# Two transformer layers on eight cores: an order of pieces rewritten, and the high queries signalled by halves

## The chip, the cores and the metric

The program runs on the eight cores of one Trainium2 chip. Every core does the same work on its own 2 of 16 sequences, and no core talks to another. The metric is the device time in microseconds of the slowest core, 153.91 as the median of 3 runs.

## The reference, cut to what matters

```python
def layer0(x, ctx):                       # post-norm, biases, LayerNorm
    x = layernorm(x + mha(x, x, x)); x = layernorm(x + mha(x, ctx, ctx))
    return layernorm(x + moe(x))          # 8 experts, top 2, relu
def layer1(x, ctx):                       # pre-norm, RMSNorm, masks
    h = x + mha(rms(x), rms(x), rms(x), mask_self)
    h = h + mha(rms(h), ctx, ctx, mask_cross)
    hn = rms(h)
    return h + shared_expert(hn) + moe(hn)   # 8 experts, top 2, silu, and one shared
# x: 16 x 128 x 128; 16 heads of 8; experts 128 -> 512 -> 128; all f32
out = layer1(layer0(x, ctx), ctx)
```

Every expert is computed for every token, and the gates weight its output.

## The kernel before, in words

A core holds two sequences, b = 0 and 1, of 128 tokens of 128 features. There are four attentions, "stages" st = 0 to 3 (self and cross of layer 0, self and cross of layer 1), and a mixture of experts after stage 1 (l = 0, experts x = 0 to 7) and after stage 3 (l = 1, x = 0 to 8). The work is cut into pieces named `piece.b.st.index`, and a string `ORDER` lists all of them once. Each engine walks through the whole string and issues the pieces that are its own, so the string fixes the order of each engine's queue; semaphores fix what waits for what between engines.

An attention of one sequence goes like this. TensorE projects keys and values (`kproj`) and queries (`qproj`). ScalarE copies the high part of the keys (`kh`) and of the queries (`qh`, then the full ones, `qf`); VectorE takes the rest of the keys (`ab`, L769 or L765) and the values (`va`, L790). The keys are spread over heads by 0-or-1 columns: by VectorE and GpSimd (`ka` L780, `kc` L1065). The high queries are spread likewise by two VectorE instructions (`qa`, L795), the low ones by GpSimd (`ql`, L1073 and L1077), and the keys once more by GpSimd (`kb`, L1089). TensorE makes the first scores in four pieces (`s1`, L429 and L430; g = 0 to 3), of which VectorE takes row maxima (`mx`, L801); VectorE negates them (`nm`, L809 or L813), TensorE transposes them (`nt`, L454), ScalarE and VectorE copy them into the query operand (`sc`, `sd`). The second scores (`s2`, L482 to L487) then come out shifted, ScalarE takes their exponentials (`ex`, L680), and TensorE multiplies by the values (`av`, L498). Both copy out (`ot0`, `ot1`), TensorE transposes to tokens (`tk0`, `tk1`), VectorE normalises (`nr`, L853 and L857), TensorE transposes back (`hb`), ScalarE copies (`at`), TensorE projects (`op`), VectorE adds the residual and takes moments (`rs`), GpSimd takes the power of -1/2 (`pw`), VectorE scales (`yn`), TensorE transposes (`fm`, L526), ScalarE copies (`ns`, L698). Stages 0 and 1 belong to layer 0, stages 2 and 3 to layer 1.

An expert is a hidden product (`h`, L545), its activation (`hr`, in layer 1 also `hs`), the output product (`y`, L565) and its weighted sum into X (`ad`, L1005). `masks` (L927 to L943) turns the masks into numbers on VectorE. `w0` to `w3` are products of zeros (L355, bf16, 128x512) that write banks nobody has yet filled; `w1` has three of them and waits for `ab`.

In the first piece of the first scores TensorE waits for keys, values and the high queries of its stage; the last of the two VectorE instructions of `qa` signals. At the end SyncE waits for the sums of b = 0, issues its 64 KB store, waits for those of b = 1, and issues its store.

Of the kernel before, what the change touches and what calls it, by code (L numbers as in the profile page):

```python
# [98 lines left out]
s2.1.0.0 rs.0.0 pw.0.0 nt.1.0.1 sd.1.0.1 kh.0.1 ex.1.0.0 yn.0.0 ab.0.1 sc.1.0.1 s2.1.0.1 va.0.1
ex.1.0.1 av.1.0.0 s2.1.0.2 kc.0.1 fm.0.0 ns.0.0 s2.1.0.3 av.1.0.1 ot0.1.0 qproj.0.1 ex.1.0.2  # L100
ex.1.0.3 av.1.0.2 av.1.0.3 qh.0.1 ot1.1.0 kb.0.1 w1.0.1 tk0.1.0 tk1.1.0 qa.0.1 s1.0.1.0 s1.0.1.1
nr.1.0 s1.0.1.2 mx.0.1.0 hb.1.0 qf.0.1 mx.0.1.1 kproj.1.1 at.1.0 op.1.0 mx.0.1.2 nm.0.1.0
s1.0.1.3 w3.1.0 nt.0.1.0 w2.0.1 kh.1.1 rs.1.0 sd.0.1.0 ql.0.1 af.0.0 mx.0.1.3 pw.1.0 sc.0.1.0
# [12 lines left out]
ad.0.0.6 ad.0.0.7 j1.0.0 pw.0.2 b2.1.0 h.1.0.2 ad.1.0.0 xb.1.0 y.1.0.1 h.1.0.3 j2.0.0 hr.1.0.2
pw.0.3 yn.0.2 ad.1.0.1 hr.1.0.3 y.1.0.2 fm.0.2 ns.0.2 h.1.0.4 hr.1.0.4 qproj.0.2 qh.0.2 kproj.0.2
h.1.0.5 kh.0.2 y.1.0.3 ad.1.0.2 qa.0.2 y.1.0.4 ab.0.2 h.1.0.6 ad.1.0.3 ka.0.2 hr.1.0.5 va.0.2
y.1.0.5 kc.0.2 ad.1.0.4 ad.1.0.5 s1.0.2.0 s1.0.2.1 mx.0.2.0 h.1.0.7 mx.0.2.1 nm.0.2.0 hr.1.0.6
s1.0.2.2 qf.0.2 s1.0.2.3 mx.0.2.2 nt.0.2.0 y.1.0.6 hr.1.0.7 y.1.0.7 mx.0.2.3 sd.0.2.0 nm.0.2.1  # L120
sc.0.2.0 ql.0.2 ad.1.0.6 nt.0.2.1 ad.1.0.7 kb.0.2 s2.0.2.0 sc.0.2.1 j1.1.0 pw.1.2 ex.0.2.0
# [6 lines left out]
s1.0.3.0 s1.0.3.1 sc.1.2.1 sd.1.2.1 s1.0.3.2 mx.0.3.0 mx.0.3.1 nm.0.3.0 kb.0.3 ql.0.3 mx.0.3.2  # L128
s2.1.2.2 s1.0.3.3 s2.1.2.3 nt.0.3.0 mx.0.3.3 mz.1.2 sd.0.3.0 ex.1.2.2 ex.1.2.3 av.1.2.1 nm.0.3.1
cw.1.2 av.1.2.2 av.1.2.3 sc.0.3.0 ot1.1.2 ot0.1.2 nt.0.3.1 s2.0.3.0 sc.0.3.1 tk0.1.2 tk1.1.2  # L130
s2.0.3.1 kproj.1.3 sd.0.3.1 ex.0.3.0 nr.1.2 hb.1.2 s2.0.3.2 ex.0.3.1 at.1.2 op.1.2 rs.1.2 kh.1.3
ex.0.3.2 pw.1.4 s2.0.3.3 mz.0.3 cw.0.3 yn.1.3 ex.0.3.3 av.0.3.0 av.0.3.1 av.0.3.2 ot0.0.3
av.0.3.3 fm.1.3 tk0.0.3 ot1.0.3 tk1.0.3 ns.1.3 qproj.1.3 ab.1.3 kc.1.3 nr.0.3 qh.1.3 qf.1.3
va.1.3 hb.0.3 at.0.3 op.0.3 qa.1.3 w1.1.3 s1.1.3.0 rs.0.3 pw.0.5 mx.1.3.0 yn.0.4 s1.1.3.1
s1.1.3.2 mx.1.3.1 fm.0.4 s1.1.3.3 kb.1.3 ns.0.4 nm.1.3.0 ql.1.3 lg.0.1 nt.1.3.0 h.0.1.0 mx.1.3.2
sc.1.3.0 mx.1.3.3 hr.0.1.0 sd.1.3.0 nm.1.3.1 h.0.1.1 s2.1.3.0 ex.1.3.0 nt.1.3.1 sc.1.3.1 s2.1.3.1
hs.0.1.0 h.0.1.2 rank.0.1 y.0.1.0 hr.0.1.1 sd.1.3.1 s2.1.3.2 le.0.1 ex.1.3.1 s2.1.3.3 mz.1.3
ad.0.1.0 ex.1.3.2 av.1.3.0 av.1.3.1 av.1.3.2 hs.0.1.1 gates.0.1 ex.1.3.3 hr.0.1.2 ot0.1.3
av.1.3.3 h.0.1.3 cw.1.3 hs.0.1.2 tk0.1.3 ot1.1.3 tk1.1.3 y.0.1.1 h.0.1.4 nr.1.3 hb.1.3 hr.0.1.3
at.1.3 y.0.1.2 hs.0.1.3 ad.0.1.1 hr.0.1.4 op.1.3 ad.0.1.2 y.0.1.3 hs.0.1.4 h.0.1.5 ad.0.1.3  # L140
y.0.1.4 hr.0.1.5 h.0.1.6 rs.1.3 hs.0.1.5 pw.1.5 yn.1.4 fm.1.4 h.0.1.7 ns.1.4 lg.1.1 ad.0.1.4
h.1.1.0 h.1.1.1 hr.1.1.0 y.0.1.5 rank.1.1 hs.1.1.0 hr.0.1.6 hs.0.1.6 hr.1.1.1 le.1.1 y.1.1.0
hs.1.1.1 h.1.1.2 hr.0.1.7 gates.1.1 hr.1.1.2 h.0.1.8 h.1.1.3 hs.1.1.2 y.1.1.1 ad.0.1.5 hr.1.1.3
ad.1.1.0 y.1.1.2 hs.1.1.3 ad.1.1.1 h.1.1.4 hs.0.1.7 hr.1.1.4 y.0.1.6 y.1.1.3 ad.1.1.2 h.1.1.5
hs.1.1.4 hr.1.1.5 hr.0.1.8 y.1.1.4 hs.1.1.5 h.1.1.6 ad.1.1.3 hr.1.1.6 hs.1.1.6 h.1.1.7 y.1.1.5
# [1064 lines left out]
```

## Time and profile before

| | |
|---|---|
| runs | 154.57, 153.91, 153.0 us; median 153.91 |
| profiled execution | 153.11 us, of which 151.3 are the span of the slowest core (core 5) |
| spans of the eight cores | 150.0 to 151.3 us |
| busy, share of the span | TensorE 93%, VectorE 68%, ScalarE 49%, GpSimd 33% |
| chain that ended last | TensorE 75%, VectorE 16%, issue 3%, DMA 2% |
| granted TensorE clock | 1.000 on all cores |

The profile shows one execution. A line of its timeline is the start of a run of like instructions, the time from the first start to the last end, the engine, the line of the kernel, the operation with its operands, and the count; in brackets stands the idle time of the engine just ahead of it and what ended it. Ends of matmuls are modelled and overlap the next start; the step from start to start is what a matmul costs TensorE.

### The profile page before, as it was taken

The page shows a single profiled execution, that of the slowest core. Times are in us where ns is not written, and L with a number is a line of the kernel's source. Part 1 is how long each engine was busy: PE and PEld are TensorE (multiplying, and loading weights), DVE is VectorE, ACT ScalarE, POOL GpSimd, SP SyncE. Part 2 cuts the span into 40 slices and gives each one's busy share as a digit, 9 for nine tenths or more (in the row PEclk, how much of TensorE's full clock was granted, in tenths as well). Part 3 has the DMA queues.
Part 4 walks back from the last instruction along what each step waited for, and adds up shares of the span by engine and source line. Part 5 has one row for each costly group of instructions (what it writes and reads, how often), then busy time and mean ns, then how long its engine had stood idle before and what let it go on. Part 6 is the DMA issues. An engine that isn't in the chain of part 4 may idle for free.

```text
span 151.3 us, 3380 instructions; the slowest of 8 cores (150.0 to 151.3 us)
## 1 busy us (share of the span) xinstructions
...
## 2 busy tenths in 40 slices
...
DMA packets 7088, 12.16 MB, mean 80 GB/s; under 512 B 920, under 2 KB 2080, under 8 KB 7072
## 3 DMA queue, kind: packets, MB, share of 16 engines
...
q8 instruction: 10, 0.16, 0.5%
...
## 4 chain that ended last, share of the span: by engine, by line
PE 75%; DVE 16%; issue 3%; DMA 2%; ACT 1%; POOL 1%; DVEq 0%; POOLq 0%
PE SC L545 21%; PE TB L565 10%; PE OB L565 9%; DVE MX L801 6%; PE SC L485 4%; PE SC L487 3%; PE OB L498 3%; PE SC L430 3%; DMA XF<-x_feat 2%; PE SC L355 2%; PE TB L512 2%; PE SC L498 2%; PE TB L406 2%; PE SC L482 1%; PE OB L526 1%
## 5 line engine op out<-in xcount | busy, mean ns | idle before, releaser
L680 ACT ACTIVATE PT<-SC 128x512 f32<-128x512 f32 x32 | 18.7, 597 | 10.3 <-PE SC L487 9.8
L1108 POOL TENSOR_TENSOR RD<-RE,EXPN 128x1 f32<-128x1 f32 x12 | 6.6, 551 | 50.2 <-DVE RE L874 25.3
L717 ACT ACTIVATE HT<-SC,CV 128x128 f32<-128x128 f32 x64 | 18.2, 367 | 9.5 <-PE SC L545 8.6
L485 PE MATMUL SC<-QA,A 128*128 128x256 f32 x64 | 20.6, 346 | 0.6 <-DVE QB L827 0.6
L722 ACT ACTIVATE HT<-SC 128x512 f32<-128x512 f32 x18 | 10.4, 597 | 17.0 <-PE SC L545 10.7
L545 PE MATMUL SC<-XT,W1b 128*128 128x128 f32 x144 | 18.4, 276 | 0.0
L801 DVE TENSOR_REDUCE MX<-SC 128x4 f32<-128x512 f32 x24 | 16.1, 686 | 2.8 <-PE SC L430 2.4
L545 PEld LDWEIGHTS SC<-XT,W1b 128*128 128x128 f32 x144 | 17.1, 192 | 0.2 <-issue 0.2
L545 PE MATMUL SC<-XT,W1a 128*128 128x128 f32 x128 | 17.2, 279 | 0.0
L988 DVE SCALAR_TENSOR_TENSOR HT<-HT,SC 128x512 f32<-128x512 f32 x18 | 12.1, 684 | 7.4 <-ACT HT L722 7.2
L487 PE MATMUL SC<-QB,KB 128*128 128x256 f32 x64 | 16.4, 281 | 0.0
L545 PEld LDWEIGHTS SC<-XT,W1a 128*128 128x128 f32 x128 | 15.5, 192 | 0.7 <-issue 0.4
L1065 POOL TENSOR_SCALAR A<-AB,CV 128x256 fp32r<-128x256 f32 x24 | 11.5, 493 | 13.8 <-DVE AB L769 9.7
L485 PEld LDWEIGHTS SC<-QA,A 128*128 128x128 f32 x64 | 12.4, 194 | 2.4 <-issue 1.5
L487 PEld LDWEIGHTS SC<-QB,KB 128*128 128x128 f32 x64 | 12.1, 190 | 0.4
L430 PE MATMUL SC<-A,QA 128*128 128x512 f32 x24 | 12.1, 536 | 0.2 <-issue 0.2
L1089 POOL TENSOR_SCALAR KB<-A 64x512 fp32r<-64x512 f32 x16 | 10.0, 622 | 2.4 <-DVE A L780 1.3
L565 PE MATMUL TB<-W2b,HT 128*128 128x128 f32 x80 | 10.6, 275 | 0.0
L795 DVE TENSOR_SCALAR QA<-QH,CV 128x256 fp32r<-128x256 f32 x16 | 7.2, 489 | 4.0 <-ACT QH L664 2.1
L565 PEld LDWEIGHTS TB<-W2b,HT 128*128 128x128 f32 x80 | 9.7, 192 | 0.0
L698 ACT ACTIVATE XT<-OB,CV 128x128 f32<-128x128 f32 x10 | 4.1, 406 | 9.7 <-PE OB L526 9.7
L565 PE MATMUL TB<-W2a,HT 128*128 128x128 f32 x64 | 8.5, 275 | 0.0
...
## 6 DMA issues: line engine op xcount, KB each, us to landing
...
```

Source lines behind the costliest of these rows:

```text
L430: pe.matmul(o[:], QA[b][:, a, j, :], A[b][:, a], start=st < 2, stop=True, skip_group_check=True).then_inc(s1[b], 1)
L485: pe.matmul(half, A[b][:, a, 2 * c2 + cc, :], QA[b][:, a], start=st < 2, stop=False, skip_group_check=True)
L487: i = pe.matmul(half, KB[b][:, a, 2 * c2 + cc, :], QB[b][:, a], start=False, stop=True, skip_group_check=True)
L545: i = pe.matmul(SC[x % 2][b][:, c * S:(c + 1) * S], W1[l][:, e, c * 128:(c + 1) * 128], XT[(1, 4)[l]][b][:], start=True, stop=True)
L565: i = pe.matmul(y_bank(b, x), HT[x % 2][b][:, c, :], W2[l][:, e, c, :], start=c == 0, stop=c == HC - 1, skip_group_check=True)
L680: act.activation(PT[b][:, u, :], s2_bank(b, u)[:], ACT.Exp, scale=SCALE).then_inc(ex[b], 1)
L717: i = act.activation(HT[x % 2][b][:, c, :], SC[x % 2][b][:, c * S:(c + 1) * S], ACT.Relu, bias=B1[:, e, c:c + 1])
L722: act.activation(HT[x % 2][b][:].rearrange("p c t -> p (c t)"), SC[x % 2][b][:], ACT.Tanh, scale=0.5).then_inc(th[b], 1)
L801: dve.tensor_reduce(MX[b][:, a, j, :], s1_bank(b, g)[:].rearrange("p (c k) -> p c k", c=CS), AX.X, ALU.max).then_inc(mx[b], 1)
L988: dve.scalar_tensor_tensor(HT[x % 2][b][:].rearrange("p c t -> p (c t)"), HT[x % 2][b][:].rearrange("p c t -> p (c t)"), 1.0, SC[x % 2][b] ...
L1065: i = pool.tensor_scalar(A[b][:, :, c, :], AB[b][:], col(CM + c), 1.0, ALU.mult, ALU.mult)
L1089: pool.tensor_scalar(KB[b][0:HALF, h].rearrange("p c t -> p (c t)"), A[b][hi_rows(h), h].rearrange("p c t -> p (c t)"), 1.0, 1.0, ALU.mult ...
```

## The change

Three things are done, and nothing of the arithmetic differs.

1. Each of the two VectorE instructions of `qa` signals, and TensorE waits for the first at g = 0 and for the second at g = 1.
2. One piece is added, `w1.1.2`: three products of zeros on TensorE after the `ab` of sequence 1 in stage 2, ahead of its first scores.
3. The string `ORDER` is a new one. Engine by engine, what moves most:
 - VectorE: in stage 0 of b = 0 `ab va qa ka` for `va ab ka qa`; `mx.1.0.2` ahead of `nr.0.0`; `mx.1.1.1` ahead of `ot0.0.1` and `mx.1.1.2` ahead of `nr.0.1`; `masks` from the middle of the first experts to ahead of `rank.0.0`; `va ab ka qa` for `qa ab ka va` in stage 2 of b = 0; in stage 2 of b = 1 `ka` ahead of `qa`, with `ab.0.3` following at once; `nm.1.2.1 va.0.3 qa.0.3` for `qa.0.3 va.0.3 nm.1.2.1`.
 - TensorE: `qproj.1.0` ahead of `s1.0.0.0`; `w1.1.1` ahead of `s2.0.1.2`; `av.0.1.0` behind `s1.1.1.1`, both now ahead of `av.0.1.1`; `s1.0.2.0` ahead of `y.1.0.5`; `nt.1.2.1` ahead of `s2.1.2.1`, `s2.1.2.2` ahead of `s1.0.3.2`, `av.1.2.0` from behind `s2.1.2.1` to behind `mz.1.2`; the last two outputs of b = 0, `y.0.1.7` and `y.0.1.8`, later, so that `y.0.1.8` is TensorE's last piece.
 - ScalarE: `ns.1.0` ahead of `ex.0.1.0` and `qh.1.1` ahead of `ex.0.1.1`; `qf.1.2` ahead of `kh.0.3` and `at.0.2`; `sc.1.2.1` ahead of `ex.1.2.0`; the identity copy `ib.0` from ahead of the first experts to the second stage.
 - GpSimd: `ql` ahead of `kb` in most stages, `x0.0` ahead of `kb.1.0`.

```diff
...
-kproj.0.0 kh.0.0 va.0.0 ab.0.0 qproj.0.0 kproj.1.0 qh.0.0 ka.0.0 kc.0.0 qf.0.0 w0.0.0 qa.0.0
...
-ot0.0.0 s1.1.0.1 ot1.0.0 s1.1.0.2 mx.1.0.1 x0.0 tk0.0.0 nm.1.0.0 tk1.0.0 kproj.0.1 nr.0.0 ql.1.0
-nt.1.0.0 w2.1.0 s1.1.0.3 mx.1.0.2 hb.0.0 sc.1.0.0 sd.1.0.0 at.0.0 mx.1.0.3 w3.0.0 nm.1.0.1 op.0.0
...
-s2.0.1.0 yn.1.0 fm.1.0 nm.0.1.1 s2.0.1.1 ab.1.1 nt.0.1.1 ex.0.1.0 ns.1.0 sc.0.1.1 ex.0.1.1
-av.0.1.0 qproj.1.1 sd.0.1.1 s2.0.1.2 s2.0.1.3 va.1.1 qh.1.1 w1.1.1 qa.1.1 kc.1.1 s1.1.1.0
-ex.0.1.2 mx.1.1.0 av.0.1.1 av.0.1.2 ot0.0.1 ex.0.1.3 av.0.1.3 s1.1.1.1 tk0.0.1 ot1.0.1 qf.1.1
-mx.1.1.1 nm.1.1.0 tk1.0.1 kb.1.1 s1.1.1.2 nr.0.1 nt.1.1.0 ql.1.1 mx.1.1.2 w2.1.1 s1.1.1.3 hb.0.1
...
-ad.0.0.3 af.1.1 masks.0 y.0.0.5 ns.1.1 ad.0.0.4 h.0.0.7 hr.0.0.6 hr.0.0.7 lg.1.0 rank.1.0
...
-qa.1.2 ka.1.2 rs.0.2 s1.1.2.0 mx.1.2.0 s1.1.2.1 s1.1.2.2 ql.1.2 s1.1.2.3 pw.0.4 mx.1.2.1 yn.0.3
-fm.0.3 nm.1.2.0 mx.1.2.2 ab.0.3 nt.1.2.0 kb.1.2 sd.1.2.0 ns.0.3 sc.1.2.0 qproj.0.3 mx.1.2.3
-qh.0.3 qa.0.3 va.0.3 qf.0.3 s2.1.2.0 nm.1.2.1 ex.1.2.0 s2.1.2.1 av.1.2.0 nt.1.2.1 kc.0.3 ex.1.2.1
...
-hs.1.1.7 ad.0.1.7 y.1.1.7 hs.1.1.8 y.1.1.8 ad.0.1.8 ad.1.1.7 ad.1.1.8
...
+kproj.0.0 kh.0.0 ab.0.0 qproj.0.0 kc.0.0 va.0.0 qh.0.0 kproj.1.0 qa.0.0 qf.0.0 ka.0.0 kh.1.0
...
+kproj.0.1 mx.1.0.2 nt.1.0.0 nr.0.0 sc.1.0.0 s1.1.0.3 w2.1.0 sd.1.0.0 hb.0.0 at.0.0 w3.0.0 op.0.0
...
+pw.1.0 mx.0.1.3 yn.1.0 s2.0.1.0 nm.0.1.1 fm.1.0 ns.1.0 s2.0.1.1 nt.0.1.1 ab.1.1 qproj.1.1 w1.1.1
+ex.0.1.0 sd.0.1.1 va.1.1 sc.0.1.1 qh.1.1 qa.1.1 s2.0.1.2 ex.0.1.1 kc.1.1 s2.0.1.3 qf.1.1 s1.1.1.0
+ex.0.1.2 s1.1.1.1 mx.1.1.0 av.0.1.0 av.0.1.1 ex.0.1.3 av.0.1.2 mx.1.1.1 ql.1.1 av.0.1.3 ot1.0.1
+ot0.0.1 s1.1.1.2 tk0.0.1 kb.1.1 tk1.0.1 nm.1.1.0 mx.1.1.2 nt.1.1.0 nr.0.1 ib.0 sc.1.1.0 w2.1.1
...
+af.0.1 masks.0 ns.0.1 ex.1.1.2 h.0.0.0 ex.1.1.3 hr.0.0.0 lg.0.0 h.0.0.1 av.1.1.2 av.1.1.3
...
+kc.1.2 qa.1.2 hb.0.2 ql.1.2 at.0.2 ab.0.3 op.0.2 rs.0.2 w1.1.2 pw.0.4 s1.1.2.0 mx.1.2.0 kb.1.2
...
+mx.1.2.2 sd.1.2.0 qh.0.3 qf.0.3 mx.1.2.3 kc.0.3 nm.1.2.1 s2.1.2.0 va.0.3 nt.1.2.1 s2.1.2.1 qa.0.3
...
+ad.1.1.6 hs.0.1.8 hr.1.1.8 hs.1.1.8 ad.1.1.7 y.1.1.8 y.0.1.8 ad.1.1.8 ad.0.1.7 ad.0.1.8
...
                     pe.wait_ge(kc[b], st + 1)
-                    pe.wait_ge(qa[b], st + 1)
+                    pe.wait_ge(qa[b], 2 * st + 1)
...
+                if g == 1:
+
+                    pe.wait_ge(qa[b], 2 * st + 2)
...
             def queries_hi(b, st):
                 dve.wait_ge(qh[b], st + 1)
                 for j in range(JS):
-                    i = dve.tensor_scalar(QA[b][:, :, j, :], QH[b][:], col(QM + j), None, ALU.mult)
-                i.then_inc(qa[b], 1)
+                    dve.tensor_scalar(QA[b][:, :, j, :], QH[b][:], col(QM + j), None, ALU.mult)\
+                        .then_inc(qa[b], 1)
...
```

## Rows read from the trace of the kernel before

**Rows 1.** Spans of the cores.

```profile
core 1: 150.0 us, clock 1.000
...
core 5: 151.3 us, clock 1.000
```

**Rows 2.** Timeline, TensorE: the first scores on core 1, then on core 5.

```profile
7.69 0.71 PE L430 MATMUL SC<-A,QA 128*128 128x512 f32 x2 [1.00 <-DVE QA L795]
...
8.94 0.81 PE L430 MATMUL SC<-A,QA 128*128 128x512 f32 x2
```

**Rows 3.** Stages: window, length, busy of PE, PEld, DVE, ACT, POOL, clock, DMA.

```profile
50.00:60.00 10.00, 10.00 (x92) 10.00 (x92) 6.39 (x26) 6.78 (x25) 1.60 (x3) 1.00 0.01 2
...
80.00:90.00 10.00, 7.90 (x72) 5.44 (x72) 8.12 (x27) 4.27 (x12) 4.92 (x10) 1.00 0.00 0
```

**Rows 4.** Timeline of core 5, start: VectorE, then TensorE.

```profile
5.73 0.29 DVE L790 COPY VA<-SC 128x128 f32<-128x128 f32 x1
...
6.09 0.71 DVE L765 SCALAR_TENSOR_TENSOR AB<-SC,CV,AB 64x128 fp32r<-64x128 f32 x2
...
7.61 0.82 DVE L795 TENSOR_SCALAR QA<-QH,CV 128x256 fp32r<-128x256 f32 x2
...
9.59 0.60 PE L406 MATMUL TB<-XF,WA 128*128 128x128 f32 x4
```

**Rows 5.** Timeline, TensorE: mask products of `s1.0.2.2` and `s1.0.2.3`.

```profile
75.35 0.38 PE L429 MATMUL OB<-MA,IDB 128*128 128x512 bf16 x1
...
75.81 0.39 PE L429 MATMUL SC<-MA,IDB 128*128 128x512 bf16 x1
```

**Rows 6.** Timeline, end of stage 0: VectorE `mx.1.0.2`, TensorE `w3.0.0`.

```profile
18.36 0.68 DVE L801 TENSOR_REDUCE MX<-OB 128x4 f32<-128x512 f32 x1
...
18.96 0.81 PE L355 MATMUL TB<-WARM 128*128 128x512 bf16 x3
```

**Rows 7.** Timeline, stage 1: ScalarE, TensorE, VectorE.

```profile
30.79 0.60 ACT L680 ACTIVATE PT<-SC 128x512 f32<-128x512 f32 x1 [1.46 <-PE SC L487]
...
31.42 0.46 ACT L698 ACTIVATE XT<-OB,CV 128x128 f32<-128x128 f32 x1
...
34.59 0.47 PE L430 MATMUL SC<-A,QA 128*128 128x512 f32 x1 [0.16 <-issue]
...
36.30 0.69 DVE L801 TENSOR_REDUCE MX<-SC 128x4 f32<-128x512 f32 x1 [0.18 <-PE SC L430]
...
37.03 0.69 DVE L809 TENSOR_SCALAR NM<-MX 128x8 fp32r<-128x8 f32 x1
```

**Rows 8.** Timeline, VectorE: first ranking. Then the window that `masks` fills.

```profile
44.45 0.17 DVE L953 TENSOR_TENSOR LG<-TB,RV 128x8 f32<-128x8 f32 x1 [2.44 <-PE TB L530]
...
54.29:57.05 2.76, 2.76 (x27) 2.76 (x26) 2.66 (x10) 1.92 (x7) 0.95 (x2) 1.00 0.00 0
```

**Rows 9.** Timeline, stages 2 and 3: VectorE, GpSimd, TensorE.

```profile
85.73 0.84 DVE L795 TENSOR_SCALAR QA<-QH,CV 128x256 fp32r<-128x256 f32 x2
...
86.50 1.29 DVE L780 TENSOR_SCALAR A<-AB,CV 128x256 fp32r<-128x256 f32 x2
...
90.78 0.59 DVE L769 TENSOR_TENSOR AB<-SC,AB 64x128 fp32r<-64x128 f32 x2
...
93.67 0.46 DVE L813 TENSOR_SCALAR NM<-MX,MF 128x8 fp32r<-128x8 f32 x1
...
85.81 1.11 POOL L1065 TENSOR_SCALAR A<-AB,CV 128x256 fp32r<-128x256 f32 x2 [3.25 <-DVE AB L769]
...
87.84 0.39 PE L429 MATMUL SC<-MA,IDB 128*128 128x512 bf16 x1 [1.20 <-DVE A L780]
...
94.35 0.38 PE L429 MATMUL SC<-MA,IDB 128*128 128x512 bf16 x1
...
94.80 0.39 PE L429 MATMUL SC<-MA,IDB 128*128 128x512 bf16 x1
```

**Rows 10.** The two stores of the result on the SyncE queue.

```profile
L346 SPq DMA_DIRECT2D out<-X x2: 343/346/348, 147.9 to 149.3; - x2
```

More of the change, by code:

```diff
@@ L98 @@
-nt.1.0.0 w2.1.0 s1.1.0.3 mx.1.0.2 hb.0.0 sc.1.0.0 sd.1.0.0 at.0.0 mx.1.0.3 w3.0.0 nm.1.0.1 op.0.0
[L99 to L103, printed above, removed]
@@ L116 @@
[L116 to L121, printed above, removed]
@@ L128 @@
[L128 to L145, printed above, removed]
@@ L146 @@
-ad.1.1.4 hr.1.1.7 y.0.1.7 y.1.1.6 h.1.1.8 hs.0.1.8 ad.0.1.6 ad.1.1.5 ad.1.1.6 hr.1.1.8 y.0.1.8
-hs.1.1.7 ad.0.1.7 y.1.1.7 hs.1.1.8 y.1.1.8 ad.0.1.8 ad.1.1.7 ad.1.1.8
+kproj.0.0 kh.0.0 ab.0.0 qproj.0.0 kc.0.0 va.0.0 qh.0.0 kproj.1.0 qa.0.0 qf.0.0 ka.0.0 kh.1.0
+kb.0.0 w0.0.0 ab.1.0 w1.0.0 qproj.1.0 s1.0.0.0 mx.0.0.0 s1.0.0.1 mx.0.0.1 s1.0.0.2 qf.1.0
+nm.0.0.0 ql.0.0 kc.1.0 w1.1.0 nt.0.0.0 mx.0.0.2 s1.0.0.3 w2.0.0 sd.0.0.0 mx.0.0.3 sc.0.0.0
+s2.0.0.0 nm.0.0.1 qh.1.0 ex.0.0.0 nt.0.0.1 ka.1.0 ql.1.0 s2.0.0.1 sc.0.0.1 sd.0.0.1 va.1.0
@@ new lines @@
+av.0.0.0 qa.1.0 ex.0.0.1 s2.0.0.2 s2.0.0.3 ex.0.0.2 s1.1.0.0 mx.1.0.0 av.0.0.1 av.0.0.2 ex.0.0.3
+av.0.0.3 x0.0 s1.1.0.1 ot0.0.0 mx.1.0.1 ot1.0.0 s1.1.0.2 tk0.0.0 kb.1.0 tk1.0.0 nm.1.0.0
+kproj.0.1 mx.1.0.2 nt.1.0.0 nr.0.0 sc.1.0.0 s1.1.0.3 w2.1.0 sd.1.0.0 hb.0.0 at.0.0 w3.0.0 op.0.0
+kh.0.1 mx.1.0.3 s2.1.0.0 nm.1.0.1 nt.1.0.1 rs.0.0 s2.1.0.1 pw.0.0 ex.1.0.0 sc.1.0.1 ex.1.0.1
+sd.1.0.1 yn.0.0 av.1.0.0 s2.1.0.2 fm.0.0 s2.1.0.3 ns.0.0 ab.0.1 ex.1.0.2 ex.1.0.3 af.0.0 av.1.0.1
+qproj.0.1 av.1.0.2 qh.0.1 kc.0.1 av.1.0.3 ot1.1.0 ot0.1.0 va.0.1 qa.0.1 w1.0.1 tk0.1.0 tk1.1.0
@@ new lines @@
+fm.1.1 ns.1.1 y.0.0.4 h.0.0.6 y.0.0.5 lg.1.0 ad.0.0.4 hr.0.0.6 rank.1.0 h.0.0.7 y.0.0.6 af.1.1
+h.1.0.0 hr.0.0.7 le.1.0 ad.0.0.5 gates.1.0 ad.0.0.6 hr.1.0.0 y.0.0.7 gt.1.0 h.1.0.1 ad.0.0.7
+y.1.0.0 j1.0.0 ad.1.0.0 gc.1.0 pw.0.2 b2.1.0 hr.1.0.1 xb.1.0 j2.0.0 h.1.0.2 y.1.0.1 hr.1.0.2
+h.1.0.3 hr.1.0.3 pw.0.3 y.1.0.2 ad.1.0.1 yn.0.2 fm.0.2 ns.0.2 h.1.0.4 hr.1.0.4 qproj.0.2
+kproj.0.2 qh.0.2 kh.0.2 h.1.0.5 y.1.0.3 ad.1.0.2 va.0.2 y.1.0.4 ab.0.2 kc.0.2 qf.0.2 ka.0.2
+qa.0.2 hr.1.0.5 ad.1.0.3 h.1.0.6 s1.0.2.0 ad.1.0.4 s1.0.2.1 mx.0.2.0 mx.0.2.1 h.1.0.7 hr.1.0.6
```

46 lines of the change are left out of this document (32 added, 14 removed).

## The prediction, made before the result was known

> **What bounds the kernel now.** I read the spans of the cores first, then the stages by windows, then each engine's timeline around the moved pieces. The spans go from 150.0 to 151.3 us [rows 1], and core 1, the shortest, starts its first scores at 7.69 against 8.94 on core 5 [rows 2]: 1.25 us there, 1.3 at the end. So what is lost or won in an early stage reaches the end undiminished, which is the rule I price everything by. The windows show two kinds of stage. Among the experts TensorE is busy for all of the time (50 to 60 us, 10.00 of 10); between the two expert blocks it is busy 7.90 of 10 at 80 to 90 us, and no other engine is full either (VectorE 8.12) [rows 3]. An order can therefore win nothing among the experts: it only has to keep TensorE fed there. It can win in the attentions, where a chain through VectorE, ScalarE and TensorE decides, and it wins what the chain's last wait gives up, until another wait is last. At the very end a tail of one sum and one store follows TensorE. The granted clock is 1.00 in both kinds of stage [rows 3].
>
> **The start.** On core 5 `va` (0.29, from 5.73) fills a wait of VectorE for the high keys, and `ab` begins at 6.09 [rows 4]. With `ab` first, `va` comes out of that gap: `ka`, now last, ends about 0.3 after the 8.43 at which `qa` ended (7.61 + 0.82). TensorE moreover does `qproj.1.0` ahead of the first scores; its four products span 0.60 [rows 4], of which the drain of the last overlaps the next piece: 0.36. The two lie beside each other, so core 5 loses up to 0.36. On a core whose TensorE idles there, as core 1 for 1.00 [rows 2], the projection is free and VectorE only swaps two pieces; the second `ka` no longer meets GpSimd's `kc`, a gain of up to half of `qa`'s 0.82, of which I allow 0.2 since GpSimd's `kb` then starts later. Bounds -0.2 and +0.36; I take +0.1, between the two kinds of core.
>
> **The signal by halves.** No instruction is added, only one more wait per stage on TensorE. A satisfied one is bounded by two steps: `s1.0.2.2` to `s1.0.2.3`, which has a wait between, 75.35 to 75.81, 0.46 [rows 5]; `s1.0.3.0` to `s1.0.3.1`, with none before, 94.35 to 94.80, 0.45 [rows 9]. So 0.00 to 0.01 each, eight times, nothing. It can give half a `qa`, 0.4, where the high queries are the last wait; that is priced in the stages below. Behind the new wait only the three remaining score pieces of the same stage are queued.
>
> **End of stage 0.** `mx.1.0.2`, 0.68 on VectorE at 18.36, now runs ahead of the two instructions of `nr.0.0`, so the normalised values come 0.68 later. On TensorE `hb.0.0`, three zeros (18.96) and `op.0.0` follow them in order, and `s2.1.0.0` behind those [rows 6]. In the old order another score piece stood before `hb.0.0` and hid part of it; I take 0.3 at `s2.1.0.0` and 0.2 at the residual, and so +0.2 on the first scores of stage 1 (bounds 0 and 0.4: all hidden, or 0.68 less the 0.3 of the moved score piece).
>
> **Stage 1.** ScalarE's `ex.0.1.0`, which started at 30.79 with `ns.1.0` behind it at 31.42 (0.46) [rows 7], must now wait for `ns.1.0` and so for sequence 1's norm: it starts about 1.1 later (31.42 + 0.46, less 30.79). TensorE's two second-score pieces wait for it. Against that, three zeros and `av.0.1.0` no longer stand between them and `s1.1.1.0`, and the half signal takes 0.4 off that piece's `qa`. I make `s1.1.1.0` come out at its old 34.59, the +0.2 absorbed. `s1.1.1.1` then follows directly instead of behind three value pieces, and VectorE's `mx.1.1.1`, which waited for it until 36.30, and `nm.1.1.0` (0.69 here, GpSimd beside it) come earlier; but `nr.0.1` now stands behind `mx.1.1.2`. VectorE does the same work without the wait of 0.18, so 0.2 is what I take. From `s1.0.1.0` to `s2.1.1.0`: -0.4 in all, bounds -0.9 (`nm` also at 0.2) and +0.7 (the 1.1 less the half signal's 0.4, nothing absorbed).
>
> **Between the expert blocks' edges.** `masks` takes 2.76; it moves into VectorE's idle 2.44 ahead of the first ranking [rows 8]. The overhang of 0.3 is hidden by the hidden products that TensorE does before `y.0.0.0`; it costs 0.3 if it isn't. The swaps among experts and the advance of `s1.0.2.0` leave TensorE full, and the end of that block is set by the sums, the junction and GpSimd's two powers, whose order is kept: 0.
>
> **Stages 2 and 3.** The longest idle stretch of TensorE here, 1.20, ends at 87.84 with `ka.1.2` [rows 9]. With `ka` first and half of `qa` behind it, the first scores may start 0.4 earlier, by half of `qa`'s 0.84. The three new zeros take no more than the 0.81 of those of `w3.0.0` [rows 6] and stand in that idle time; `op.0.2` before them comes later, as `qf.1.2` now runs ahead of its copy, and at most 0.1 of the zeros shows. But VectorE takes `ab.0.3` (0.59) right behind `qa`, before the row maxima, so maxima and `nm.1.2.0` come no earlier, and `s2.1.2.0` stays where it was. What does gain is `nm.1.2.1`: it ended at 94.13 behind `qa.0.3` and `va.0.3`, and now goes ahead of them, some 1.3 earlier. `s1.0.3.0`, 94.35, follows at about 93.7, with `av.1.2.0` moved out of its way. Since the value piece is only put off and the exponentials of sequence 1 wait for `sc.1.2.1`, I carry a good third of that 0.65 to `s2.0.3.0`: -0.25. Bounds -0.75 (everything is kept) and +0.2 (the exponentials are late and TensorE has to wait for them).
>
> In that stretch VectorE's two instructions on `qa.1.2` take 0.84 and those on `ka.1.2` 1.29, with GpSimd's `kc` (from 85.81) beside them [rows 9]. The Trainium skill, "SBUF — State Buffer", section "Who interferes with whom", says that the two engines share one pair of ports and that the second to start is blocked for the whole of the first's instruction. The long durations agree. By that rule `ka`, put first, is held by `kc`, the scores start no earlier, and the sum would be higher by the 0.3 of the rival *GpSimd holds `ka`* below.
>
> **The tail.** Sequence 0 now ends last. SyncE waits for it before it issues either store, so both are issued at the end, one behind the other: the second store leaves one issue, 0.346, later than now, where the first had gone 1.4 ahead (147.9 and 149.3) [rows 10]. +0.35, bounds 0.3 and 0.45. TensorE's own work in the last block is the same, and I find no new gap in it.
>
> **Sum.** +0.1 + 0.2 - 0.4 - 0.25 + 0.35 = 0.0: no change. Against the profiled execution that is its own 153.11 (span 151.3 and 1.8 around it), which lies 0.8 under the median of the runs shown; on that median, 153.91, I forecast 153.9.
>
> **The rivals.** *The attentions keep what they win* (faster): -0.2 at the start, 0 in stage 0, -0.9 in stage 1, -0.75 in stages 2 and 3, +0.35 at the tail: -1.5, so 152.4; a little more wherever a wait I did not price goes too. For it: the row maximum that waited for TensorE and the ranking of `nm.1.2.1` are real waits. Against: in both places another piece is put in front on the same engine (`mx.1.1.2`, `ab.0.3`). *The exponentials become the last wait* (slower): in stage 1 `ex.0.1.0` stands 1.1 behind where it was, ScalarE then also does `qh.1.1` and `qf.1.1` between the other exponentials, and TensorE's `av.0.1.3` ends the stage. It decides from the point at which the last of the four ends after 35.0, that is where the values and not the maxima are last; then +0.7 instead of -0.4 and, with stages 2 and 3 at +0.2, the sum is +0.1 + 0.2 + 0.7 + 0.2 + 0.35 = +1.55: 155.5. *The half signal is never last*: the second half or the keys end the wait everywhere; 0.2 less in stage 1 and nothing in stages 2 and 3, +0.45: 154.4. *GpSimd holds `ka`*: VectorE's 0.84 + 1.29 stay, only swapped [rows 9], the scores start where they did, and `ab.0.3` (0.59) then puts the maxima off by more than the 0.3 that TensorE's `fm.0.3` and `nt.1.2.0` had in hand: +0.3, 154.2.
>
> **How the numbers follow.** A measurement of this kernel tells about 1%, 1.5 us, from no change. The forecast 0.40, the half signal never last 0.14 and GpSimd's hold 0.10, all within 1%: 0.64. Faster rival 0.22, slower rival 0.14. No change alone would go from 152.8 to 155.0 by the uncertainty of the terms; to leave no more than 2 in 10 out, the range takes in most of the faster rival and stops short of the slower one: 152.2 to 155.1.
>
> **What would show it.** On every core the second store issued some 0.4 behind the first, instead of 1.4. `s1.1.2.0` earlier against `op.0.2`, with the idle stretch of 1.20 filled by zeros; `mx.1.2.0` not earlier. `ex.0.1.0` starting after `ns.1.0`. The start of the first expert block within 0.5 of 43 us after taking off the start of the first scores. The forecast is wrong if the time from first scores to the last product, the same on all cores before, changes by over 1.5 us: then one of the attention terms is wrong, and the stage in which the offset appears says which.

## The result, and the profile of the changed kernel

The changed kernel is slower by 0.8%: 154.69 us (median of 20 runs) against 153.40 (20 runs of the kernel before beside them), a ratio of 1.0078 with a 95% interval of [1.0052, 1.0105], so 1.2 us. The forecast was no change. Ratios and all counts below leave out runs in a slow state (a whole die slow, or the time over 1.5% above the kernel's fastest), 3 of the 20 of the changed kernel.

Three things have to be read together: the spans of all eight cores, the granted clock of each, and the distances between fixed points of the program on each core. The first view is that of the spans, which answers to [rows 1]:

```profile
core 0: 151.0 us, clock 0.999
core 1: 151.1 us, clock 0.998
core 2: 152.2 us, clock 0.987
core 3: 150.7 us, clock 1.000
core 4: 152.0 us, clock 0.989
core 5: 154.0 us, clock 0.987
core 6: 150.7 us, clock 1.000
core 7: 152.0 us, clock 0.989
```

Four cores have a mean granted clock of 0.987 to 0.989, the others 0.998 to 1.000. The four take 152.0 us and more, the others 150.7 to 151.1. On core 4 the windows of [rows 3] (length, busy of PE, PEld, DVE, ACT, POOL, granted clock, DMA), made finer, show where:

```profile
87.00:88.00 1.00, 0.58 (x3) 0.17 (x2) 0.90 (x6) 0.00 (x0) 0.32 (x1) 1.00 0.00 0
88.00:89.00 1.00, 0.00 (x0) 0.00 (x0) 1.00 (x2) 0.00 (x0) 1.00 (x2) 1.00 0.00 0
89.00:90.00 1.00, 0.40 (x2) 0.21 (x3) 1.00 (x4) 0.28 (x1) 0.81 (x3) 1.00 0.00 0
90.00:91.00 1.00, 1.00 (x6) 0.93 (x7) 0.94 (x3) 0.36 (x2) 1.00 (x3) 0.85 0.09 16
91.00:92.00 1.00, 1.00 (x6) 0.85 (x5) 0.93 (x4) 0.52 (x2) 0.78 (x2) 0.50 0.03 8
...
93.00:94.00 1.00, 1.00 (x5) 0.83 (x4) 0.50 (x2) 0.95 (x3) 0.90 (x3) 0.50 0.00 0
94.00:95.00 1.00, 1.00 (x7) 0.47 (x6) 0.27 (x1) 0.70 (x2) 0.91 (x3) 0.95 0.00 0
```

TensorE does nothing from 88 to 89 us and 0.40 of the next; then it is full, and its granted clock is 0.50 (the lower level, 1.2 GHz in place of 2.4) from within the window at 90 until 94. The timeline of TensorE on the same core (start, duration, line, tile, count, idle time before it and what ended it) shows what lies ahead:

```profile
85.09 0.49 PE L524 MATMUL OB<-WA,AT 128*128 128x128 f32 x2 [0.93 <-ACT AT L694]
85.41 0.81 PE L355 MATMUL SC<-WARM 128*128 128x512 bf16 x3
86.06 0.38 PE L432 MATMUL SC<-MA,IDB 128*128 128x512 bf16 x1
...
89.36 0.33 PE L529 MATMUL OB<-CV,YN 128*128 128x128 f32 x1 [1.77 <-DVE YN L923]
...
90.53 0.91 PE L406 MATMUL TB<-XT,WA 128*128 128x128 f32 x4
91.23 0.63 PE L485 MATMUL SC<-MA,IDB 128*128 128x512 bf16 x1
```

This answers to the 1.20 at 87.84 in [rows 9]. `s1.1.2.0` starts at once behind the new zeros, three score tiles follow, and then TensorE waits 1.77 for VectorE's `yn.0.3`. On core 3, whose clock never fell, the same steps, the VectorE and GpSimd work ahead of them, and the two products that took 0.91 and 0.63 on core 4:

```profile
84.10 0.84 DVE L783 TENSOR_SCALAR A<-AB,CV 128x256 fp32r<-128x256 f32 x2
...
84.86 1.29 DVE L798 TENSOR_SCALAR QA<-QH,CV 128x256 fp32r<-128x256 f32 x2
...
86.18 0.59 DVE L772 TENSOR_TENSOR AB<-SC,AB 64x128 fp32r<-64x128 f32 x2
86.80 0.29 DVE L894 TENSOR_TENSOR X<-OB,X 128x128 f32<-128x128 f32 x1
...
87.54 1.28 DVE L804 TENSOR_REDUCE MX<-SC 128x4 f32<-128x512 f32 x2
...
91.24 0.27 DVE L816 TENSOR_SCALAR NM<-MX,MF 128x8 fp32r<-128x8 f32 x1
...
84.16 1.11 POOL L1068 TENSOR_SCALAR A<-AB,CV 128x256 fp32r<-128x256 f32 x2 [3.25 <-DVE AB L772]
...
85.75 0.38 PE L432 MATMUL SC<-MA,IDB 128*128 128x512 bf16 x1
...
89.06 0.33 PE L529 MATMUL OB<-CV,YN 128*128 128x128 f32 x1 [1.78 <-DVE YN L923]
...
90.24 0.61 PE L406 MATMUL TB<-XT,WA 128*128 128x128 f32 x4
90.69 0.38 PE L485 MATMUL SC<-MA,IDB 128*128 128x512 bf16 x1
```

Behind the first expert product of layer 0 the distances between fixed points agree to about 0.1 us on all cores of a kernel at the same clock; ahead of it, from the first scores on, the cores differ by up to 0.4 (34.00 to 34.41 before). In the profiled executions (medians over the cores; the two first lines without the cores that start late):

| stretch | before | after, clock kept | after, clock fallen |
|---|---|---|---|
| start of the span to first scores | 8.20 | 8.35 | 8.35 |
| first scores to first expert product of layer 0 | 34.03 | 33.73 | 33.73 |
| from there to `s1.1.2.0` | 44.71 | 44.11 | 44.11 |
| from there to first expert product of layer 1 | 23.29 | 24.13 | 25.24 |
| from there to TensorE's last product | 37.78 | 37.87 | 37.87 |

(The first two figures of "after" take all kernels with the changed front and the half signal, 66 cores.) A core that keeps its clock loses 0.2 us up to TensorE's end, a core whose clock falls 1.3. The end of the program answers to [rows 10]: the two stores on core 3 are issued one behind the other.

```profile
L346 SPq DMA_DIRECT2D out<-X x2: 347/388/430, 148.2 to 148.6; - x2
```

From TensorE's last product to the end of the span core 3 takes 2.9 us (147.75 to 150.7), core 5 of the kernel before 2.4 (148.90 to 151.3).

The kernel before isn't free of falls either. Its profiled execution had none, but in 94 runs that stood beside the experiments the mean clock was under 0.993 on 284 of 752 cores, and such a core took 151.1 us against 150.6; where in the program those falls lie, no profile shows. In the changed kernel it was 67 of 136, at 152.0 against 151.1. So a core that keeps its clock is 0.5 slower after the change, one that loses it 0.9 slower, and the slowest of eight sets the time.

### The profile page after: what moved, and what is told of

The parts are those of the page before. It is cut to its first block, busy times and chain, and to the rows that moved or that the text cites. A ratio compares the mean times of both kernels' runs of the same rounds, so it can differ in the third digit from the quotient of the medians.

```text
span 154.0 us, 3390 instructions; the slowest of 8 cores (150.7 to 154.0 us)
## 1 busy us (share of the span) xinstructions
PE 142.9 (93%) x1205; PEld 118.2 (77%) x1205; DVE 103.6 (67%) x320; ACT 75.0 (49%) x209; POOL 50.5 (33%) x102
## 4 chain that ended last, share of the span: by engine, by line
PE 77%; DVE 14%; DMA 3%; issue 2%; ACT 2%; SPq 1%
PE SC L548 20%; PE TB L568 10%; PE OB L568 9%; DVE MX L804 6%; PE SC L488 5%; PE SC L490 4%; PE OB L501 3%; DMA XF<-x_feat 3%; PE SC L485 3%; PE TB L515 2%; PE SC L433 2%; PE SC L501 2%; PE TB L406 2%; PE SC L355 2%; PE TB L457 1%
## 5 line engine op out<-in xcount | busy, mean ns | idle before, releaser
L488 PE MATMUL SC<-QA,A 128*128 128x256 f32 x64 | 21.4, 356 | 0.5 <-DVE QB L830 0.4
L548 PE MATMUL SC<-XT,W1b 128*128 128x128 f32 x144 | 17.9, 276 | 0.0
L1008 DVE SCALAR_TENSOR_TENSOR X<-TB,G,X 128x128 f32<-128x128 f32 x16 | 5.6, 348 | 5.4 <-PE TB L568 5.1
L1008 DVE SCALAR_TENSOR_TENSOR X<-OB,G,X 128x128 f32<-128x128 f32 x16 | 5.6, 348 | 4.4 <-PE OB L568 4.2
```

The costliest lines, as they stand in the source:

```text
L488: pe.matmul(half, A[b][:, a, 2 * c2 + cc, :], QA[b][:, a], start=st < 2, stop=False, skip_group_check=True)
L548: i = pe.matmul(SC[x % 2][b][:, c * S:(c + 1) * S], W1[l][:, e, c * 128:(c + 1) * 128], XT[(1, 4)[l]][b][:], start=True, stop=True)
L1008: dve.scalar_tensor_tensor(X[b][:], y_bank(b, x), share, X[b][:], ALU.mult, ALU.add)\
```

## The experiments

Theory A, the granted clock: the order opens an idle stretch on TensorE, the clock falls behind it on some cores, and that with the tail is the loss. Theory B, the order's own chain: stages 2 and 3 are longer by their waits, and the clock only goes with it. All kernels in one table; a fall is a core of a run with a mean granted clock under 0.993, which tells that the clock fell and not where; spans are medians over all cores of all runs; ratios are to runs of the kernel before on the same chip.

| kernel | ratio of times | falls | span, clock kept | span, clock fallen |
|---|---|---|---|---|
| before | 1 | 284 of 752 | 150.6 | 151.1 |
| after | 1.0078 [1.0052, 1.0105] | 67 of 136 | 151.1 | 152.0 |
| fill | 1.0026 [0.9988, 1.0064] | 0 of 80 | 151.1 | |
| ab_late | 1.0016 [0.9982, 1.0050] | 0 of 80 | 151.1 | |
| tail_swapped | 1.0054 [1.0015, 1.0094] | 42 of 80 | 150.6 | 151.6 |
| fill_tail | 1.0003 [0.9964, 1.0043] | 1 of 96 | 150.6 | 153.0 |
| order_alone | 1.0030 [0.9993, 1.0068] | 0 of 96 | 151.4 | |
| no_zeros | 1.0119 [1.0066, 1.0173] | 14 of 24 | 151.25 | 151.95 |
| s_early | 1.0047 [1.0015, 1.0079] | 26 of 72 | 151.4 | 151.9 |
| rest_new | 1.0077 [1.0046, 1.0108] | 41 of 80 | 150.8 | 151.9 |
| half_alone | 0.9966 [0.9931, 1.0001] | 33 of 80 | 150.2 | 150.8 |
| half_zeros | 0.9993 [0.9966, 1.0020] | 0 of 88 | 150.2 | |
| front_new | 0.9975 [0.9940, 1.0009] | 24 of 72 | 150.5 | 151.0 |
| front_zeros | 0.9975 [0.9945, 1.0005] | 0 of 88 | 150.4 | |

**fill: zeros into the idle stretch.** The changed kernel with one piece more.

```diff
+            def zeros_fill(b, st):
+                pe.wait_ge(qf[b], st + 1)
+                keep_clock(TB[b], 7)
...
-s1.1.2.2 fm.0.3
+s1.1.2.2 w5.1.2 fm.0.3
```

> The changed kernel with seven more zero products (w5.1.2) behind s1.1.2.2, in the stretch of the third attention of sequence 1 in which TensorE otherwise does nothing for 1.77 us (row at 89.36 on core 4). The zero products write a score buffer that is written anew afterwards; the result is the same. Theory A, the granted clock: the changed kernel is slower because that idle stretch makes the clock fall to its lower level on about half of the cores, which costs such a core 1.0 us (median span 152.05 against 151.1). Then no core falls here in stage 2, every span is 150.5 to 151.3, and the time is 153.3 to 153.7, no slower than before. Theory B, the order itself: stages 2 and 3 and the tail are longer by their own chain, and the clock only goes along with it. Then the time stays at 154.5 to 154.9, whatever the clock does.

This is as theory A had it. Nothing of the chain is touched, `s1.1.2.0` to the experts stays 24.13, no core falls, and two thirds of the loss are gone (1.0078 to 1.0026; the ends of the two intervals overlap, 1.0052 to 1.0064). The time, 153.57, is the one expected; spans over 151.3 were not, and 4 of 10 runs have a core of 152.7 or more. TensorE on core 4:

```profile
87.66 1.69 PE L355 MATMUL TB<-WARM 128*128 128x512 bf16 x7
89.59 0.33 PE L534 MATMUL OB<-CV,YN 128*128 128x128 f32 x1 [0.25 <-DVE YN L930]
```

**ab_late: the shorter stretch.**

```diff
-at.0.2 ab.0.3 op.0.2
+at.0.2 op.0.2
...
-mx.1.2.2 sd.1.2.0
+mx.1.2.2 ab.0.3 sd.1.2.0
```

> The changed kernel with one step moved: ab.0.3, which the change put ahead of the reciprocal sums and the maxima of sequence 1, goes back behind mx.1.2.2. It occupied VectorE for 0.59 us ahead of them. Theory A (clock): the chain from the first scores to the next work of TensorE shortens by up to 0.6 us, the idle stretch of 1.77 us with it, so fewer cores fall or none does; 153.5 to 154.3. Theory B (order): s1.0.3.0 needs ab.0.3 and so starts later by as much as the maxima win; no change, 154.5 to 154.9.

Here too the chain keeps its length, 24.16 in place of 24.13, since `s1.0.3.0` needs `ab.0.3`. The maxima come 0.62 earlier (`mx.1.2.0` at 45.27 behind the first expert product, against 45.89), the idle stretch is 1.15 on core 3, and no core falls:

```profile
88.54 0.33 PE L529 MATMUL OB<-CV,YN 128*128 128x128 f32 x1 [1.15 <-DVE YN L923]
```

By theory B nothing should have been won. It is 0.6% that is won, and the interval lies under that of the changed kernel, so the clock is a cause and not a companion. Theory A too was wrong in one thing: the chain did not shorten.

**tail_swapped: the other store first.**

```diff
-            for b in range(NB):
+            for b in reversed(range(NB)):
                 sp.wait_ge(acc[b], sum(EXPERTS))
```

> The changed kernel with SyncE's last two loops in the other order, so that sequence 1 is stored ahead of sequence 0. In the changed kernel the two stores of the end are issued one right behind the other, 0.82 us from the first issue to the second's end, though the output that is first done could have gone earlier. Both theories expect the end of each core 0.3 to 0.4 us sooner; the time then 154.3. Theory A adds that the clock falls as in the changed kernel, since nothing ahead of the end is touched.

The issues are 0.9 apart, and the first no longer waits for the sequence that ends last (core 0):

```profile
L346 SPq DMA_DIRECT2D out<-X x2: 343/346/348, 147.2 to 148.1; - x2
```

From TensorE's last product to the end core 0 takes 2.36 (147.64 to 150.0), as before the change; the spans are 0.4 to 0.5 shorter with and without a fall, the falls stay (42 of 80). The tail is a cost of its own, 0.5 on a core and 0.2% to 0.3%, some 0.4 us, in the time (1.0078 to 1.0054, and 1.0026 to 1.0003 in the next pair), though these intervals overlap.

**fill_tail: both repairs.**

```diff
+s1.1.2.2 w5.1.2 fm.0.3
...
+            for b in reversed(range(NB)):
```

> The changed kernel with both repairs: the zero products w5.1.2 in the idle stretch, and sequence 1 stored first. The first alone took the falls away (0 of 80 core executions, 153.57 us against 154.58), the second alone took 0.5 us off the span of cores without a fall (150.6 against 151.1). If the two costs are separate and together the whole loss, spans are 150.6 without a fall and the time is 152.9 to 153.2, no slower than the kernel before. If the order's own chain loses something else (theory B), the time stays over 153.7.

The spans came out as expected, the median (153.52) 0.3 above it; the ratio is 1.0003. The one fall in 96 has a span of 153.0, 2.4 over the others, which is more than a fall behind this stretch costs; no profile shows where it lies. The loss is gone with two repairs that leave every other step where the change put it.

**order_alone: the signal undone.** The changed order and its zeros, the high queries signalled once.

```diff
-                    pe.wait_ge(qa[b], 2 * st + 1)
+                    pe.wait_ge(qa[b], st + 1)
...
                if g == 1:
...
-                    pe.wait_ge(qa[b], 2 * st + 2)
+                    pass
...
-                    dve.tensor_scalar(QA[b][:, :, j, :], QH[b][:], col(QM + j), None, ALU.mult)\
-                        .then_inc(qa[b], 1)
+                    i = dve.tensor_scalar(QA[b][:, :, j, :], QH[b][:], col(QM + j), None, ALU.mult)
+                i.then_inc(qa[b], 1)
```

> The changed kernel with the high queries signalled once again, as in the kernel before, and nothing else undone: the order alone, zeros included. The half signal alone took 0.4 us off the span of a core without a fall (150.2 against 150.6), where the prediction said 0.0. If that is its worth, a core without a fall takes 151.4 to 151.6 here against 151.1 in the changed kernel, and the time is 154.8 to 155.2. If the prediction's term is right (the second half is never last), spans and time are those of the changed kernel, 151.1 and 154.4 to 154.7. Falls as in the changed kernel by theory A, on about half of the cores.

The expectation missed in the important point: no core of 96 falls, the time is 153.94 and not 154.8 to 155.2, and the ratio is 1.0030 where it is 1.0078 with the signal (the ends of the intervals overlap), though a core that keeps its clock is 0.3 slower (151.4). In the changed order the signal wins 0.3 on such a core and brings the falls with it. TensorE on core 0:

```profile
86.92 0.38 PE L432 MATMUL SC<-MA,IDB 128*128 128x512 bf16 x1 [0.44 <-issue]
...
89.63 0.33 PE L529 MATMUL OB<-CV,YN 128*128 128x128 f32 x1 [1.18 <-DVE YN L923]
```

Without the half signal `s1.1.2.0` starts 0.61 later (44.72 behind the first expert product, against 44.11), while `fm.0.3` waits for the same VectorE chain. The stretch behind the three score tiles is 1.18 instead of 1.78. So it is the half signal that makes the stretch long: it brings the scores forward by 0.6, of which only 0.26 reaches the experts of layer 1 (68.50 to 68.24 from those of layer 0), and the rest turns into idle time in front of the busy part. The 68.50 also shows the price of the order by itself: it is 68.00 in the kernel before.

**no_zeros: the change without its zeros.**

```diff
-rs.0.2 w1.1.2 pw.0.4
+rs.0.2 pw.0.4
```

> The changed kernel without its own zero products w1.1.2 ahead of s1.1.2.0; all else as changed. Theory A (clock): the stretch ahead of s1.1.2.0 is idle for 0.93 us and then about 0.9 us more, so the fall begins earlier, at the first scores or in the idle stretch behind them, on as many cores or more. A fall that begins there lies partly under the wait for VectorE and costs 0.4 to 0.8 us in place of 1.1; the time is 154.0 to 154.7. Theory B, and the prediction on record (zeros hidden, cost nothing): 154.5 to 154.7, and the same steps at the same distances.

The fall does not begin earlier and is not cheaper: on core 0 the products of `s1.1.2.0` to `s1.1.2.2` still take 0.58, then comes the same wait, and those behind it are slow.

```profile
86.19 0.38 PE L432 MATMUL SC<-MA,IDB 128*128 128x512 bf16 x1 [0.36 <-POOL A L1068]
...
89.62 0.33 PE L529 MATMUL OB<-CV,YN 128*128 128x128 f32 x1 [1.78 <-DVE YN L923]
...
90.52 0.99 PE L433 MATMUL SC<-A,QA 128*128 128x512 f32 x1
```

The way to the experts takes 25.13 to 25.40 with a fall and 24.27 to 24.29 without. Six of eight profiled cores fell, 14 of 24 over the runs; with so few runs the ratio (1.0119) says only that it isn't better. The median, 155.88, lies over what both theories gave. What the prediction said of the zeros themselves holds: with them `s1.1.2.0` starts 0.13 later (44.11 against 43.98), and nothing of it is left at the experts (68.24 against 68.26).

**s_early: the stretch in two parts.**

```diff
-s1.1.2.2 fm.0.3 nm.1.2.0 ns.0.3 nt.1.2.0 s1.1.2.3
+s1.1.2.2 s1.1.2.3 fm.0.3 nm.1.2.0 ns.0.3 nt.1.2.0
```

> The changed kernel with one step of TensorE moved: s1.1.2.3, which the change put behind fm.0.3 and nt.1.2.0, goes ahead of fm.0.3. Its score tile is free as soon as mx.1.2.0 is read, about 1.0 us before fm.0.3 can start, so that the idle stretch of 1.78 us is cut into two. Theory A (the clock): no core falls, or few, spans 151.1, time 153.4 to 153.8, although no engine's work changes. Theory B (the chain of VectorE): the chain is the same, so the time stays at 154.3 to 154.8.

Theory A expected too much here: the median is 154.80. The wait is cut as planned (core 0), but 26 of 72 cores still have a fall. In the profile three have one: two behind this stretch, at 25.01 to 25.04 against 24.46 for the others, and one at the start of the program (core 4, below). The others are 0.33 slower than in the changed kernel.

```profile
88.90 0.39 PE L432 MATMUL SC<-MA,IDB 128*128 128x512 bf16 x1 [0.99 <-DVE MX L804]
```

So the length of the longest wait alone doesn't tell: cores with 0.99 and 0.17 behind it fell here, none with 1.18 fell in order_alone.

**rest_new and front_new: where the loss lies.** Both orders have the same steps ahead of `qproj.0.2`, so that their parts can be exchanged; both kernels have the half signal. rest_new takes the old order up to `hr.1.0.4` and the changed one behind it, front_new the other way round (in shorthand here; the kernels write the strings out).

```diff
+ORDER = BEFORE[:299] + AFTER[299:]
...
+ORDER = AFTER[:299] + BEFORE[299:]
```

> The half signal, the order of the kernel before up to hr.1.0.4 (stages 0 and 1 and the experts of layer 0), and from qproj.0.2 on the changed order with its zeros: both orders have the same steps on either side of that cut. Theory A: the whole loss lies behind the cut (the fall of the clock at the second scores of sequence 1, and the tail), so the time is that of the changed kernel within 0.4 us, 154.3 to 154.9, with falls on about half of the cores. Theory B with its loss in the reordered front (stages 0 and 1 not giving what was predicted): 153.0 to 153.6.

> The half signal, the changed order up to hr.1.0.4 (stages 0 and 1 and the experts of layer 0), and from qproj.0.2 on the order of the kernel before, without zeros: the mirror of the run that took the changed order only behind the cut. The prediction gave the front +0.1 at the start, +0.2 at the end of stage 0 and -0.4 in stage 1. Theory A: the front gives or takes little (from the traces -0.15 to +0.1 between the first scores and the experts), so a core without a fall takes 150.1 to 150.4, falls cost 0.6 as with the half signal alone, and the time is 152.6 to 153.1. Theory B, with a loss in the front: 153.5 or more.

rest_new is the changed kernel in all but 0.3 us of span: the same falls, the same 25.23 to 25.25 with and 24.10 to 24.14 without. front_new has the price of a fall that the old order has. The changed front costs 0.3 of span in both pairs (150.8 to 151.1, 150.2 to 150.5). In the profiles of the kernels with the half signal it costs 0.2 ahead of the first scores (8.12 to 8.35), wins 0.1 from there to the experts (33.84 to 33.73), and loses 0.1 more up to `s1.1.2.0` (44.71 to 44.81 with the old rest, 44.01 to 44.11 with the new one). The median of front_new, 153.56, is above the 153.1 expected, its ratio 0.9975.

**half_alone, half_zeros, front_zeros: the old rest.** half_alone is the order before with the half signal (the code of the change, no step moved); half_zeros adds the zeros, and front_zeros is front_new with the same zeros.

```diff
-rs.0.2 s1.1.2.0
+rs.0.2 w1.1.2 s1.1.2.0
```

> The kernel before, in its own order, with nothing of the change but the signal of the high queries in two steps: the product for queries times mask is signalled for each half, and TensorE's third and fourth score tiles wait for the second. No zeros are added and no step is moved. Expected by the prediction: nothing (0.0), because the second half is never what ends a wait; a gain of 0.3 us is the most, where the first scores of an attention wait for the last of the mask products. Theory A and theory B say the same: 153.1 to 153.9.

> The kernel before, in its own order, with the half signal of the high queries and the three zero products w1.1.2 ahead of s1.1.2.0, and no step moved. With the half signal alone the clock fell on five of eight profiled cores at the first scores of the third attention of sequence 1 (from 87.3 on core 0), behind waits of 0.66 and 1.20 us, and such a core took 23.73 to 23.94 us from s1.1.2.0 to the experts of layer 1 against 23.29 to 23.38. Theory A (clock): the zeros fill 0.81 us of the second wait, no core falls or hardly one, spans are 150.2 and the time is 152.3 to 152.6, 1.0 us under the kernel before. Theory B (order): the zeros do nothing, or delay s1.1.2.0 by what they run over, 0.0 to 0.4; 152.8 to 153.2.

> The same with the three zero products w1.1.2 ahead of s1.1.2.0: the half signal, the changed front, the old rest, the zeros. A candidate against both kernels. Theory A: no core falls, every core without a late start takes 150.1 to 150.4, and the time is 152.5 to 153.0 where no core starts late. Theory B: 152.8 to 153.4, with or without the zeros.

In the code the wait for the second half stands ahead of the second score tile (g = 1), not of the third and fourth, as the expectation has it. The signal alone took 0.4 off the span of a core, where nothing was expected: 0.2 between the first scores and the experts (34.03 to 33.84), none behind (44.71 and 23.29 as before). In its profile five cores fell, now at the scores:

```profile
86.62 0.39 PE L432 MATMUL SC<-MA,IDB 128*128 128x512 bf16 x1 [1.20 <-DVE A L783]
...
87.69 0.99 PE L433 MATMUL OB<-A,QA 128*128 128x512 f32 x1
```

That fall costs 0.65 at most (23.94 against 23.29) and 1.1 in the changed order. In the old order it lies on score tiles (on core 0 from about 87.3 to 91, ahead of the second scores), in the changed order on projections and second scores (the 0.91 and 0.63 above). That the first are cheaper because VectorE's maxima come late there anyway fits this, but was not tested by itself. Three zeros ahead of `s1.1.2.0` end it (0 of 88 in both kernels with them). The spans did as expected, the time did not: 153.56 for half_zeros and 153.50 for front_zeros, where 152.3 to 152.6 and 152.5 to 153.0 were expected. For half_zeros one reason shows in the spans: in 6 of 11 runs a core was more than 0.9 over its kind, as late starts are (last section), in 3 of 10 of half_alone. For front_zeros it is 3 of 11; there the time outside the spans is longer (time less the longest span: median 2.4, against 1.8 in the kernel before beside it), and why is not known. No kernel here is shown faster than the one before; half_alone (0.9966) and front_zeros (0.9975) come nearest. Their intervals, and that of fill_tail, lie wholly under the changed kernel's.

## Why the prediction was wrong

**The step that failed is "Stages 2 and 3", -0.25.** Measured from the first expert product of layer 0 to that of layer 1 it is +0.24 on a core that keeps its clock (68.00 to 68.24) and +1.35 on one that doesn't. The prediction carried its gain to `s2.0.3.0`. Core 3 after, to be read against core 5 before (the first expert product, then `s2.0.3.0`; of core 5 also `mx.1.2.0`):

```profile
41.64 1.16 PE L548 MATMUL SC<-XT,W1a 128*128 128x128 f32 x8
...
97.50 0.38 PE L485 MATMUL SC<-MA,IDB 128*128 128x512 bf16 x1
...
43.13 1.16 PE L545 MATMUL SC<-XT,W1a 128*128 128x128 f32 x8
...
88.55 1.28 DVE L801 TENSOR_REDUCE MX<-SC 128x4 f32<-128x512 f32 x2
...
99.02 0.38 PE L482 MATMUL SC<-MA,IDB 128*128 128x512 bf16 x1
```

That piece starts 55.86 behind the first expert product (97.50 less 41.64) against 55.89 (99.02 less 43.13), so almost nothing of the 0.25 arrived; the medians are 55.86 against 55.92, and 56.97 on the cores whose clock fell. So the fall has taken its 1.1 by there. A core that keeps its clock loses only behind `s2.0.3.0`, at the end of stage 3, where the prediction put nothing: `fm.0.4` comes 0.13 later (66.97 against 66.84), and `nt.1.3.0` now stands ahead of the first expert product. What each of these is worth was not tested. In the prediction's own words:

- "the first scores may start 0.4 earlier": 0.60 (44.71 to 44.11). Right in kind.
- "maxima and `nm.1.2.0` come no earlier, and `s2.1.2.0` stays where it was": `mx.1.2.0` starts 45.90 behind the experts of layer 0 on core 3 (87.54 less 41.64) against 45.42 on core 5 before (88.55 less 43.13), 0.48 later, because `ab.0.3` stands ahead of the residual and the maxima (ab_late, where it doesn't, has them 0.62 earlier), and `s2.1.2.0` is 0.32 later (49.04 against 48.72). Here the prediction had both ends of the idle stretch, the scores 0.4 earlier and the maxima not, and did not draw the line between them: what the first wins is idle time of TensorE in front of the second scores.
- `nm.1.2.1` "some 1.3 earlier": its start came 0.94 earlier (91.24 less 41.64 against 93.67 less 43.13), its end 1.13, and `s1.0.3.0`, said to win 0.65, won 0.19 (51.03 against 51.22).
- "The granted clock is 1.00 in both kinds of stage": true of one profiled execution, in which no core had fallen, and taken as a constant. No rival had a fall of the clock in it, so that the time lies inside the range of 152.2 to 155.1 is luck. Of the 1.2 us this is the larger part: fill against after, 0.52% or 0.8 us.

The rival *GpSimd holds `ka`* had the right sign for a wrong reason. `ka`, put first, took 0.84 beside `kc`, and `qa` behind it 1.29: the pair of durations stayed and changed places, and the scores did start earlier. The Trainium skill, "SBUF — State Buffer", section "Who interferes with whom", would have the second engine to start blocked; the trace agrees only in part. `ka` started 0.06 ahead of GpSimd's `kc`, which took 1.11 as before, and `ka` itself was longer (0.84) than the 0.60 of the same piece on this core at 7.25, with GpSimd idle; the longest was the VectorE work behind it.

**The other steps.** *The start*, +0.1: 8.20 to 8.35 in the profiles, so of that size. *End of stage 0 and stage 1*, +0.2 and -0.4: together -0.30. `ex.0.1.0` behind `ns.1.0` by 1.1 was 1.07, `s1.1.1.0` came out at its old place (25.63 behind the first scores against 25.65), and `nm.1.1.0` ended 0.75 sooner. Core 3 shows it, to be read against [rows 7] (first scores 7.94 here, 8.94 there):

```profile
30.51 0.46 ACT L701 ACTIVATE XT<-OB,CV 128x128 f32<-128x128 f32 x1 [1.21 <-PE OB L529]
30.86 0.59 ACT L683 ACTIVATE PT<-SC 128x512 f32<-128x512 f32 x1
...
33.57 0.63 PE L433 MATMUL SC<-A,QA 128*128 128x512 f32 x2
...
35.54 0.43 DVE L812 TENSOR_SCALAR NM<-MX 128x8 fp32r<-128x8 f32 x1
```

*The masks*: they fill VectorE from 40.44 on, and the ranking starts at 43.36 without the wait of 2.44 of [rows 8], 0.40 later behind the first expert product (1.72 against 1.32). Of that overhang at most 0.1 shows at `s1.1.2.0`, the 0.1 that the changed front loses up to there (44.71 to 44.81). *The tail*, +0.35: 0.5. *The half signal*, "eight times, nothing": right in that no instruction is added; in the old order it gave 0.2 to 0.4, in the changed one 0.26 up to the experts of layer 1, and with it the falls.

The prediction's sign for the start of the experts, 43 us behind the first scores, had a wrong number: before it is 34.19 on core 5 (43.13 less 8.94). Its sign of being wrong, 1.5 us from the first scores to the last product, was too coarse: that time moved by +0.03 on a core that keeps its clock and by +1.14 on one that doesn't.

Without the clock the account is +0.15 - 0.30 + 0.24 + 0.09 (layer 1) + 0.5 (tail), some +0.7, near the +0.5 of the spans.

**What stays open.** Why s_early falls and order_alone doesn't; why only some cores fall under the same instructions; why the time gained nothing where zeros took the falls out of the old order; which step at the end of stage 3 makes the loss of a core that keeps its clock.
